# Routing by column-wise ranks and 16-bit one-hots, with tile 0 looked up first, in a routed MLP with split weights

**Trace summary.** How to read it: one execution, slowest core, us unless ns; L and a number is a source line. 1 busy time by engine, 2 the same in 40 slices (tenths; PEclk the granted TensorE clock), 3 DMA queues, 4 the chain that set the end, 5 groups by cost and what they waited for, 6 DMA issues and landing times.

```text
span 416.1 us, 6065 instructions
## 1 busy us (share of the span) xinstructions
PE 371.9 (89%) x1756; PEld 305.0 (73%) x1756; DVE 250.4 (60%) x461; ACT 140.0 (34%) x241; POOL 98.1 (24%) x135
## 2 busy tenths in 40 slices
PE   0116999999999998999999999999999999999991
PEld 0015788888878876888888888888888888888881
DVE  6998788878887796754645524645424545422234
ACT  4502454455544533633232223232222322222220
POOL 4562445555544222000100300100200100200003
PEclk9999999999999999999999999999999999999996
DMA  7345445556452132530000130000130000100002
GB/s 272 137 132 168 146 148 186 166 171 203 135 182 76 50 126 73 209 127 2 0 2 0 76 126 0 1 0 0 76 126 0 0 0 0 76 25 0 0 2 102
DMA packets 14956, 34.52 MB, mean 83 GB/s; under 512 B 2400, under 2 KB 2400, under 8 KB 14944
## 3 DMA queue, kind: packets, MB, share of 16 engines
q1 hardware_dynamic: 10624, 20.21, 14.9%
q0 software_dynamic: 4320, 14.16, 9.9%
HBM read 25.19 MB, written 9.18 MB: 83 GB/s over the span
## 4 chain that ended last, share of the span: by engine, by line
PE 67%; DMA 10%; DVE 10%; issue 6%; POOL 3%; POOLq 1%; ACT 0%; DVEq 0%
PE bank L1041 38%; PE bank L1048 19%; PE bank L931 7%; DMA x_rows<-rows,inow 7%; PE bank L923 2%; POOL rows L357 2%; DVE work L245 1%; DMA rows<-x,gidx 1%; DMA x_rows<-rows,sidx 1%; DVE shifted L632 1%; DMA rows<-x,inow 1%; DVE work L684 1%; PE bank L945 1%; POOL rstd L368 1%; DVE is_low L614 1%
## 5 line engine op out<-in xcount | busy, mean ns | idle before, releaser
L1041 PE MATMUL bank<-work,wgu 128*128 (+1 forms) x720 | 167.0, 385 | 1.3 <-DVE work L684 1.3
L1041 PEld LDWEIGHTS bank<-work,wgu 128*128 128x128 f32 x720 | 133.1, 188 | 28.5 <-issue 1.6
L931 PE MATMUL bank<-work 128*128 x432 | 110.4, 405 | 3.7 <-DVE work L684 2.9
L931 PEld LDWEIGHTS bank<-work 128*128 128x128 f32 x432 | 80.0, 191 | 21.1 <-issue 4.8
L1048 PE MATMUL bank<-work,hp 128*128 128x512 f32 x352 | 88.5, 394 | 0.5 <-DVE hp L819 0.5
L814 DVE SCALAR_TENSOR_TENSOR sh<-bank,gs,sh 128x512 f32<-128x512 f32 (+1 forms) x45 | 33.2, 739 | 89.0 <-PE bank L1041 88.9
L1048 PEld LDWEIGHTS bank<-work,hp 128*128 128x128 f32 x352 | 65.1, 188 | 13.9 <-DVE hp L819 0.9
L518 ACT ACTIVATE sh<-bank,gs 128x512 f32<-128x512 f32 (+1 forms) x45 | 30.5, 679 | 86.9 <-PE bank L1041 86.1
L522 ACT ACTIVATE hp<-sh 128x512 fp32r<-128x512 f32 (+1 forms) x45 | 28.0, 622 | 85.3 <-DVE sh L814 85.3
L819 DVE TENSOR_TENSOR hp<-sh,hp 128x512 fp32r<-128x512 f32 (+1 forms) x45 | 30.6, 680 | 30.2 <-ACT hp L522 30.0
L368 POOL TENSOR_TENSOR rstd<-ve,half 128x1 f32<-128x1 f32 x31 | 17.9, 577 | 129.6 <-DVE ve L651 129.6
(11 more groups left out here) (125 smaller groups left out, 251.8 us busy)
## 6 DMA issues: line engine op xcount, KB each, us to landing
raw<-guT SPq DMA_DIRECT2D x16, 352.0 KB, 3.0
ctx_in<-ctxT SPq DMA_DIRECT2D x4, 1024.0 KB, 8.9
rows<-x_rows SPq DMA_DIRECT2D x8, 512.0 KB, 4.2
checked<-dwT SPq DMA_DIRECT2D x11, 256.0 KB, 3.2
rows<-dwT SPq DMA_DIRECT2D x11, 256.0 KB, 2.9
dsb<-down_s SPq DMA_DIRECT2D x1, 256.0 KB, 5.1
out<-rows,oidx POOLq DMA_INDIRECT x16, 2.7
rows<-x,inow POOLq DMA_INDIRECT x12, 3.5
```

What stands on the lines that cost most here:

```text
L931: mm = pe.matmul(out_ps[:, :], part(s)[:, c * P:(c + 1) * P], ctx_w(e, c, w), start=n == 0, stop=n == last)
L1041: mm = pe.matmul(out_ps[:, tiles.start * P:tiles.stop * P], wgu[:, row + h, w, c * P:(c + 1) * P], moving, start=n == 0, stop=n == last)
```

**Old kernel.**

- time, median of 3 runs: 417.48 us (417.26 to 417.58)
- the profiled execution's own time, and its span: 417.87 us, 416.1 us
- busy in the span: TensorE, VectorE, ScalarE, GpSimd: 371.9, 250.4, 140.0, 98.1 us
- busy from 0 to 30 us: TensorE, VectorE, ScalarE, GpSimd: 2.49, 25.45, 10.45, 15.96 us
- busy from 30 to 42 us: the same: 7.77, 10.35, 2.97, 3.87 us
- granted TensorE clock, share of full speed: 0.992

**Reference program.**

```python
def reference(x, ids, ctx, g_xattn, g_ffn, gate_w, up_w, down_w, gate_s, up_s, down_s):
    def routed(h):
        expert = jnp.minimum(jnp.clip(ids, 0, 24999) // 6250, 3)
        out = jnp.zeros_like(h)
        for e in range(4):
            z = jnp.einsum('bsd,fd->bsf', h, ctx[e])
            y = jnp.einsum('bsf,df->bsd', jax.nn.silu(z) * z, ctx[e])
            out = jnp.where((expert == e)[..., None], y, out)
        return out
    def mlp(h):                       # h as (2048, 512)
        g = jnp.einsum('th,ih->ti', h, gate_w) * gate_s
        u = jnp.einsum('th,ih->ti', h, up_w) * up_s
        return jnp.einsum('ti,hi->th', jax.nn.silu(g) * u, down_w) * down_s
    x = x + jnp.tanh(g_xattn[0]) * routed(layernorm(x))
    return x + jnp.tanh(g_ffn[0]) * mlp(layernorm(x))
```

**Change tried.** The routing computes each token's rank inside its expert by matrix products over all 64 expert columns, rounds by adding and subtracting a large constant, and keeps operands of the one-hots in 16 bits with the token column innermost. A one-column product gives the rows of tile 0 ahead of the other tables. The rest parts of all expert weights are computed on VectorE, those of experts 2 and 3 between the first steps; the loads of experts 2 and 3 are issued once tile 0 has landed. The checks of the down weights move from steps 1 to 11 to steps 6 to 16. TensorE's waits are placed between the passes of an expert product. The order of GpSimd's first gathers and powers changes.

```diff
-POOL_LO = 5
-POOL_LO_NEXT = 7
-POOL_LO_LATE = 14
+ROUND = 1.5 * 2 ** 30
+CHECK_AT = 6
+FIRST = 2
...
+        tile_up = rt("tile_up", [P, CT], F32)
+        minus_low = rt("minus_low", [P, CT], FP16)
+        high = rt("high", [P, CT], FP16)
+        rank_up = rt("rank_up", [P, CT], FP16)
+        token = rt("token", [P, CT], FP16)
+        token_0 = rt("token_0", [P, CT], FP16)
+        minus_j = rt("minus_j", [P, P, CT], FP16)
+        is_low = rt("is_low", [P, P, CT], FP16)
+        tile_of = rt("tile_of", [P, STEPS, CT], FP16)
+        is_high = rt("is_high", [P, STEPS, CT], FP16)
+        in_tile = rt("in_tile", [P, 2, STEPS, CT], FP16)
         dump = rt("dump", [P, STEPS], F32)
+        empty = rt("empty", [P, STEPS], F32)
...
-            for e in range(EXPERTS):
+            for e in range(2):
                 sp.dma_start(ctx_in[:, e], ctx_v[e]).then_inc(ctx_landed[e], 16)
-            sp.wait_ge(S["x_landed"], 16)
+            sp.wait_ge(first_landed[0], 16)
+            for e in range(2, EXPERTS):
+                sp.dma_start(ctx_in[:, e], ctx_v[e]).then_inc(ctx_landed[e], 16)
             for s, src in enumerate((gate_s, up_s)):
                 sp.dma_start(gs[:, s, :], src).then_inc(S["small_in"], 16)
             sp.wait_ge(S["table_loaded"], 1)
...
-            with sp.Fori(RAWS, RAWS + IC - 2) as q:
+            checks_from = CHECK_AT + RAWS
+            with sp.Fori(RAWS, checks_from) as q:
                 next_piece(q)
-                c, c_before, c_checked = sp.snap(q - 2), sp.snap(16 * (q - 2)), sp.snap(q - 2)
+            with sp.Fori(checks_from, PIECES) as q:
+                next_piece(q)
+                before_q = CHECK_AT + RAWS - 2
+                c, c_before, c_checked = (sp.snap(q - before_q), sp.snap(16 * (q - before_q)),
+                                          sp.snap(q - before_q))
                 sp.wait_ge(S["check_landed"], c_before)
                 hold(sp)
                 sp.wait_ge(S["bits_done"], c_checked)
                 hold(sp)
                 check_row(c)
-            with sp.Fori(RAWS + IC - 2, PIECES) as q:
-                next_piece(q)
+            for c in range(2 + PIECES - checks_from, IC):
+                sp.wait_ge(S["check_landed"], 16 * c)
+                sp.wait_ge(S["bits_done"], c)
+                check_row(c)
             def load_rows(b):
...
+            exact = dict(allow_small_or_imprecise_dtypes=True)
             pool.memset(half[:, :], -0.5).then_inc(S["consts"], 1)
...
+            pool.iota(bound[:, :, :], pattern=[[PER_EXPERT, EXPERTS - 1], [0, CT]], base=PER_EXPERT,
+                      channel_multiplier=0).then_inc(S["consts"], 1)
+            pool.memset(not_before[:, :], -1.0).then_inc(S["consts"], 1)
             pool.memset(ones16[:, :], 1.0).then_inc(S["consts"], 1)
...
+            pool.memset(minus16[:, :], -1.0).then_inc(S["consts"], 1)
+            pool.memset(half_tile[:, 0, :], (P - 1) / (2 * P)).then_inc(S["consts"], 1)
+            pool.memset(half_tile[:, 1, :], 0.0).then_inc(S["consts"], 1)
+            pool.wait_ge(S["consts"], 7)
+            pool.affine_select(out=not_before[:, :], in_=not_before[:, :], compare_op=ALU.is_ge, fill=0.0,
                                base=0, pattern=[[-1, P]], channel_multiplier=1).then_inc(S["consts"], 1)
...
             pool.iota(token[:, :], pattern=[[1, CT]], base=0, channel_multiplier=CT, **exact)\
                 .then_inc(S["consts"], 1)
...
+            pool.iota(minus_j[:, :, :], pattern=[[-1, P], [0, CT]], base=0, channel_multiplier=0, **exact)\
+                .then_inc(S["consts"], 1)
+            pool.iota(tile_of[:, :, :], pattern=[[P, STEPS], [0, CT]], base=0, channel_multiplier=0, **exact)\
+                .then_inc(S["consts"], 1)
+            pool.iota(dump[:, :], pattern=[[P, STEPS]], base=TOKENS + 1, channel_multiplier=1, **exact)\
                 .then_inc(S["consts"], 1)
             pool.iota(tile_at[:, :], pattern=[[P, STEPS]], base=0, channel_multiplier=0, **exact)\
                 .then_inc(S["consts"], 1)
             pool.iota(shifts[:, :], pattern=[[2, PACKED]], base=0, channel_multiplier=0)\
                 .then_inc(S["consts"], 1)
...
+            pool.memset(ident[:, :], 0.0).then_inc(S["consts"], 1)
+            pool.wait_ge(S["consts"], 15)
+            pool.affine_select(out=ident[:, :], in_=ident[:, :], compare_op=ALU.not_equal, fill=1.0,
+                               base=0, pattern=[[-1, P]], channel_multiplier=1).then_inc(S["consts"], 1)
+            pool.memset(low_bits, 0).then_inc(S["bits_clear"], 1)
+            pool.wait_ge(S["consts"], 16)
...
-            pool.memset(low_bits, 0).then_inc(S["bits_done"], 1)
-            for n in range(POOL_LO):
-                ctx_lo(pool, n)
+            pool.wait_ge(S["first_ready"], 1)
+            gather(ring_slot(0), gidx[:, 0:1], first_landed[0])
             pool.wait_ge(S["tables_ready"], 1)
-            for k in range(5):
-                if k:
-                    pool.wait_ge(S["x_landed"], 16 * k)
-                gather(ring_slot(k), gidx[:, k:k + 1])
-                if k == 0:
-                    for n in range(POOL_LO, POOL_LO_NEXT):
-                        ctx_lo(pool, n)
-                if k == 1:
-                    inverse_std(0)
-                if k == 2:
-                    for n in range(POOL_LO_LATE, EXPERTS * KC):
-                        ctx_lo(pool, n)
-                    inverse_std(1)
+            gather(ring_slot(1), gidx[:, 1:2], first_landed[1])
+            gather(ring_slot(2), gidx[:, 2:3])
+            inverse_std(0)
+            inverse_std(1)
+            pool.wait_ge(S["x_landed"], 16)
+            gather(ring_slot(3), gidx[:, 3:4])
             inverse_std(2)
+            pool.wait_ge(S["x_landed"], 16 * 2)
+            gather(ring_slot(4), gidx[:, 4:5])
             inverse_std(3)
-            pool.wait_ge(S["x_landed"], 16 * 5)
+            pool.wait_ge(S["x_landed"], 16 * 3)
...
-            for e in range(EXPERTS):
+            def ctx_hi(e):
                 act.wait_ge(ctx_landed[e], 16)
                 for c in range(KC):
                     act.activation(ctx_w(e, c, 0), ctx_in[:, e, c, :], ACT.Copy).then_inc(S["ctx_hi"], 1)
-            act.wait_ge(S["small_in"], 16 * 5)
-            act.activation(tg[:, :], gg[:, :], ACT.Tanh).then_inc(S["gates_ready"], 1)
             def x_hi(m, b, u, turned=xt_ps):
                 act.wait_ge(S["xt_done"], m + 1)
...
                 act.activation(junk[:, :], wgu[:, ds(q // 2, 1), 1, ds(q % 2 * PIECE, PIECE)].bitcast(F32),
                                ACT.Abs, accum_out=lo_sums[:, ds(q, 1)]).then_inc(S["sums_done"], 1)
+            ctx_hi(0)
+            ctx_hi(1)
             x_hi(0, 0, 0)
+            ctx_hi(2)
             silu(0)
             x_hi(1, 0, 0)
+            ctx_hi(3)
+            act.wait_ge(S["small_in"], 16 * 5)
+            act.activation(tg[:, :], gg[:, :], ACT.Tanh).then_inc(S["gates_ready"], 1)
             with act.Fori(1, PIECES + 1) as k:
                 h_hi(k - 1)
                 piece_hi(k - 1)
...
+            def over_tile(a):
+                return a[:, :].unsqueeze(1).to_broadcast([P, STEPS, CT])
             dve.memset(at_least[:, 0, :], 1.0)
             dve.memset(at_least[:, EXPERTS, :], 0.0)
+            dve.memset(seen[:, 0:1], 0.0)
             dve.memset(ones_f[:, :], 1.0)
+            dve.wait_ge(S["consts"], 2)
             dve.wait_ge(S["ids_in"], 16)
...
+            then(dve.tensor_tensor(at_least[:, 1:EXPERTS, :],
+                                   ids_i[:, :].unsqueeze(1).to_broadcast([P, EXPERTS - 1, CT]),
+                                   bound[:, :, :], ALU.is_ge))
+            dve.tensor_tensor(of[:, :, :], at_least[:, 0:EXPERTS, :], at_least[:, 1:EXPERTS + 1, :],
+                              ALU.subtract).then_inc(S["route_sb"], 1)
+            dve.wait_ge(S["route_sb"], 1)
+            dve.tensor_tensor_scan(seen[:, 1:], ones_f[:, :], of[:, :, :].rearrange("p e c -> p (e c)"), 0.0,
+                                   ALU.mult, ALU.add).then_inc(S["route_sb"], 1)
+            count_up, count = bank[2][:, 0:EXPERTS], bank[2][:, EXPERTS:2 * EXPERTS]
             dve.wait_ge(S["route_pe"], 1)
...
+            then(dve.tensor_scalar(rounded[:, :], count_up, (P + 1) / 2, ROUND, ALU.max, ALU.add))
+            dve.wait_ge(S["route_pe"], 2)
+            then(dve.tensor_tensor(own_rank[:, :, :], of[:, :, :], bank[3][:, 0:EXPERTS * CT]
+                                   .rearrange("p (e c) -> p e c", e=EXPERTS), ALU.mult))
+            dve.scalar_tensor_tensor(out=gap[:, :], in0=rounded[:, :], scalar=ROUND, in1=count,
+                                     op0=ALU.subtract, op1=ALU.subtract)
+            then(dve.tensor_reduce(rank[:, :], own_rank[:, :, :].rearrange("p e c -> p c e"), AX, ALU.add))
+            before_gap = rank
+            for e in range(EXPERTS - 1):
```

(190 more changed lines are left out.)

120 lines of the change are left out of this document (7 added, 113 removed).

**Effect.** The edit saved 2.9% of the run time.

The changed kernel took 405.6 us (median of 4 runs, 404.94 to 406.21) against 417.53 us for the kernel before; the ratio is 0.9713, 95% interval 0.9699 to 0.9728, or 11.9 us less. The forecast was 405.8 us.

The account below looks back on a forecast made before the run. VectorE was taken as the bound up to about 42 us, with TensorE busy all of 56 to 80 us. The sum was 417.5 - 12 - 1.2 + 1.5, giving 405.8 us, range 402.5 to 409.5 us.

Parts of the forecast that it names:

- one sum for the start of the first product: Before the first expert product: conversions and bit operations go, three splits take 0.64 us each; start near 20 us, 13 us sooner.
- the bound before the first product: Up to about 42 us VectorE is the bound: busy 25.45 us of the first 30, TensorE 2.49 us.
- Tile 0's column: In routing: ready near 8.5 us, from some fifteen small operations at 0.2 us and 1.2 to 2.3 us of one-hots.
- The first hidden copy: Copy of the first product's turned hidden tile, at 40.46 us before: comes near 28.5 us, 12 us sooner.
- GpSimd's power for tile 2's normalisation: GpSimd's third power, which waited behind a gather's issue ahead of the second product: the new order gains 1.2 us more.
- Late splits: Six splits put 2 us into each of steps 1 and 2, less the 0.7 us check; 1 us taken back.
- The old step of about 6.5 us: Experts' stage after the second product: each step takes about 6.5 us, TensorE being busy all of 56 to 80 us.
- The reduction at the end: Last reduction, now at the end of the experts' stage: takes back 0.5 us.
- The gather of tile 0: Gather ahead of the first normalisation, started at 18.72 us before: starts 10 us sooner; VectorE still has tables and splits.

**Why the prediction was right, and where a term was off.**

The main cause of the gain is that VectorE no longer shares its time with GpSimd's subtractions. In the kernel before, 16-column conversions took 1.26 us beside them. With all splits moved to VectorE, and the routing left as it was, the same operation took 0.17 us and the kernel 411.19 us instead of 417.72: 6.5 of the 11.9 us, although VectorE took on nine splits of 0.64 us. With the rest of the change on top, but the weights' loads, copies and splits in the old order, the kernel took 408.55 us (2.6 us less). That step holds the new routing, the early lookup, the moved checks, TensorE's waits and GpSimd's order of gathers, and no run separates them. The new order of splits, copies and loads gave the remaining 2.95 us by the medians. The three add up to 12.1 us and not 11.9, as the runs belong to different series, in which the kernel before took 417.53 to 417.72 us.

The prediction worked out one sum for the start of the first product, 13 us sooner, in which the conversions and bit operations go and the splits stay short. It didn't say how much hangs on GpSimd's subtractions. Moving them away brings 7.1 of the 13.7 us with every conversion still in place.

A rule of the Trainium skill bears on this. Its page "SBUF — State Buffer", section "SBUF: two separate sides", says that VectorE and GpSimd share one pair of ports as "an exclusive lock, not a bandwidth split", and that a VectorE operation in a two-port mode, or one with two inputs in SBUF beside a GpSimd operation that reads SBUF, is blocked while GpSimd holds them. The traces agree that VectorE is blocked and not merely slowed: with three splits handed back to GpSimd a cast of 38 numbers took 3.75 us beside 3.70 us of subtractions, and 0.16 us without them.

Point by point:

- VectorE was forecast to be the bound before the first product, and TensorE to start near 20 us, 13 us sooner. It started at 19.77 us, 13.7 us sooner. Tile 0's column was forecast near 8.5 us and came at 8.07 us.
- The first hidden copy was forecast near 28.5 us, and came at 28.76 us, 11.7 us sooner.
- GpSimd's power for tile 2's normalisation, now ahead of a gather's issue and not behind it, was to add 1.2 us: the second product started 13.2 us sooner, so it was 1.5 us.
- Late splits were to take 1 us back in steps 1 and 2. The lead fell from 13.2 to 12.1 us there.
- The old step of about 6.5 us was forecast to stay. It did, but for 0.4 us that the kernel before lost, spread over steps 3 to 11, and the changed one didn't. The sum had no term for it, and its cause is open.
- The reduction at the end was put at 0.5 us. It was mis-sized: the last check stands there too, and together they cost 1.2 us. On the other side, the kernel before paid for the same pair in the middle of the stage, 0.9 us near 115 us, which the sum left out. The net loss is 0.3 us. With the pair moved two steps forward in the changed kernel, the stall moved along with it: 0.85 us lost there and 1.1 us saved at the end. The run with the splits moved and the old routing has it where the kernel before does, with products 3.64 and 3.60 us apart (106.02, 109.66, 113.26 us).
- The gather of tile 0 was forecast to start 10 us sooner, with VectorE's own work setting the first normalisation all the same. Both held (9.18 us instead of 18.72, and VectorE didn't wait for it). The early lookup behind it bought nothing: without it the gather started at 11.03 us, and the kernel took 404.41 us, 1.2 us less than the changed one. VectorE had tables and splits to do until 15 us in either case.

In the profiled executions the lead was 11.7 us at the first hidden copy (12 forecast), 1.5 us more at the second product (1.2), 1.0 us less behind the late splits (1), 0.4 us more up to step 11 (no term), 0.3 us less for check and reduction (0.5), and 0.6 us less in other places (no term), 0.4 of it behind the start of the second MLP. So part of the closeness of 405.8 to 405.6 us is luck: errors of up to 0.6 us, of both signs, cancel.

**What to carry to other kernels.**

Before giving elementwise work to an idle GpSimd, look at how long VectorE's small operations take beside it: if a 16-column conversion takes 1.26 us there and 0.17 us elsewhere, the help can cost more than it brings, as it did here, where VectorE was the bound. An earlier transfer pays only if its consumer waits for it; put work that is ready in front of the consumer first, and the transfer hides. The chain of a profile names the event that came last before an instruction, which need not be one that the instruction waits for. In the kernel before it named a gather, where VectorE's own queue had a check and a reduction ahead of the normalisation. So read the waiting engine's program and timeline too, and before a long operation is priced in its new place, look up what it costs in the old one.

**What the runs showed of the hardware.**

TensorE's first expert product is slow, and not equally slow from run to run. In the changed kernel's profile its twelve matmuls took 5.49 us (628 ns as the usual record), in a later product 3.01 us. With the same front part, but the checks moved, the same twelve took 4.37 us, of which the last records are some 394 ns. TensorE had sat idle for 3.32 us before the transposes of tile 0. In the busy times by microsecond, here of the changed kernel, three matmuls are counted in a microsecond of the first product, and six in one of the next:

```profile
20.00:21.00 1.00, 1.00 (x3) 0.81 (x4) 1.00 (x2) 0.56 (x2) 0.00 (x0) 1.00 1.00 321
...
28.00:29.00 1.00, 1.00 (x6) 0.81 (x5) 0.81 (x4) 1.00 (x4) 0.38 (x1) 1.00 0.09 34
```

The clock column reads 1.00 in both, but it also does so where the trace has no record of the clock. The first record, at full clock (2.4 GHz), comes only at these times (us):

| kernel | first product starts | first clock record, at full | the product's twelve matmuls took |
|---|---|---|---|
| changed | 19.77 | 25.86 | 5.49 |
| without the early lookup | 19.43 | 23.83 | 5.05 |
| before | 33.45 | 37.54 | 4.91 |
| before, all splits on VectorE | 26.36 | 30.14 | 4.76 |
| changed, checks moved | 19.57 | 22.51 | 4.37 |

Up to that record the matmuls start 0.43 us apart, behind it 0.23 us. In the changed kernel the whole first product lies ahead of it. So the clock accounts for the slow matmuls. That the level ahead of the record is the lower one, 1.2 GHz, is inferred from these distances, as no record stands there.

The difference of 1.1 us in the first product, between the changed kernel and the one with the checks moved, is near the spread of the changed kernel's own times, 404.94 to 406.21 us, of which its profile shows the longest. So a lead of about 1 us between two single traces can be the clock alone. The Trainium skill's page "TensorE: Matmul & The Clock Gate", section "What's actually happening", says that "the default state is throttled, and activity releases the throttle", and that the number of slow matmuls varies between runs of one kernel. The traces agree: twelve in the changed kernel's profile, some seven with the checks moved. No run here kept TensorE busy ahead of tile 0.

GpSimd's three subtractions in a row held back one VectorE operation for all 3.70 us, not for one of them. In the kernel before, where the conversions took 1.26 us each beside five such subtractions of 1.24 us, operations did get in between.
